# Row shifts of groups 1 and 2 by 32-column products and a VectorE copy, in place of transfers

### What does this kernel compute?

```python
def gat(item, entity, adj, W, a):            # layer 0
    scores = ((item @ W) @ a1)[:, None] + ((entity @ W) @ a2)[None, :]
    e = jnp.where(scores > 0, scores, 0.2 * scores)
    e = jnp.where(adj > 0, e, NEG_BIG)
    return jax.nn.elu(jax.nn.softmax(e, axis=1) @ entity + item)

def gcn(x, adj, U):                          # layer 1
    deg = adj.sum(axis=0)
    return jax.nn.relu(jnp.einsum('ji,jd->id', adj, x) @ U.T / deg[:, None])

h = jnp.maximum(layernorm(x), 0);  x = x + gat(h, entity, adj, W, a)
h = jnp.maximum(layernorm(x), 0);  x = x + gcn(h, adj, U)
```

### What does the change do?

The shifts of groups 1 and 2 (`i < BY_PE`, with `BY_PE = 3`) go the way that those of group 0 went: VectorE writes them into `turn`, TensorE makes one 32-column product for each block into rows 96 to 127 of `w`, and one copy takes these to `bi`. That copy is VectorE's (`copy_shifts`) for groups 1 and 2, at the tile `copy_r`; for group 0 it stays ScalarE's. Groups 3 and 4 keep the transfers. `turn` is prepared for 8 blocks instead of 3. Some entries of the tables of order move by one or a few tiles.

```diff
-    GUARD_TILES = [(4, 8, 10, 11, 11, 15, 15, 18, 18, 19, 20, 24),
-                   (0, 1, 3, 3, 4, 6, 6, 7, 9, 10, 14, 14, 20, 20, 21, 21),
-                   (2, 4, 6, 10, 10, 13, 14, 15, 16, 21, 21, 22, 22, 23, 24, 26),
-                   (4, 10, 13, 13, 14, 14, 16, 17, 17, 17, 19, 19, 19, 22, 23, 24)]
+    GUARD_TILES = [(4, 8, 9, 11, 11, 14, 14, 17, 19, 20, 20, 24),
+                   (1, 1, 3, 4, 4, 6, 6, 7, 9, 10, 12, 14, 19, 20, 21, 21),
+                   (2, 4, 6, 9, 10, 14, 14, 16, 17, 21, 21, 21, 22, 23, 24, 26),
+                   (4, 11, 13, 14, 14, 15, 16, 17, 17, 17, 20, 21, 21, 22, 23, 24)]
...
-        'normalise': (None, 2, 3, 2, 1),
+        'normalise': (None, 2, 3, 1, 1),
...
-        'high': (None, 24, 21, 26, 21),
+        'high': (None, 24, 21, 27, 21),
...
-        'copy_r': (27, 28, 29, 27, None),
-        'centre': (8, 1, 3, None, None),
-        'squared': (27, 25, 28, None, None),
+        'copy_r': (29, 28, 29, 27, None),
+        'centre': (8, 1, 2, None, None),
+        'squared': (25, 26, 28, None, None),
...
-        'scaled': (31, 30, 31, None, None),
-        'centre_0': (1, None, None, None, None),
+        'scaled': (31, 31, 31, None, None),
+        'centre_0': (0, None, None, None, None),
...
-        'variance_0': (8, None, None, None, None),
+        'variance_0': (10, None, None, None, None),
...
-        'reduce_v': (5, None, None, None, None),
+        'reduce_v': (4, None, None, None, None),
...
-        'turn_u': (2, None, None, None, None),
-        'copy_u': (2, None, None, None, None),
+        'turn_u': (3, None, None, None, None),
+        'copy_u': (5, None, None, None, None),
...
-    AHEAD_TILES = (3, 4, 4, 7, 8, 10, 12, 13, 13, 15, 17, 17, 19, 20, 21, 22, 23, 25, 28, 28)
+    AHEAD_TILES = (3, 4, 4, 7, 8, 10, 12, 13, 13, 15, 17, 17, 18, 20, 21, 22, 23, 25, 28, 28)
...
+    BY_PE = 3
...
+        def shift_rows(i):
+
+            nb = GROUPS[i][1] - GROUPS[i][0]
+            if i == 0:
+                return w[96:P, 3, 0:nb * R]
+            return w[96:P, i % 2 * 2:i % 2 * 2 + 2, 0:nb // 2 * R]
...
-                sp.wait_ge(halves_copied, i)
-                if i >= BI_SLOTS:
-                    sp.wait_ge(masked, NC * (i - BI_SLOTS + 1))
+                if i < BY_PE:
+                    continue
+                sp.wait_ge(halves_copied, i - BY_PE + 1)
+                sp.wait_ge(masked, NC * (i - BI_SLOTS + 1))
...
-                if i + 1 < NI:
+                if BY_PE <= i + 1 < NI:
                     if at('copy_r', i, c):
                         copy_halves(i + 1)
...
-            nc.vector.memset(turn[:, 0:3, 29:30], -BIG).then_inc(consts_dve, 1)
+            nc.vector.memset(turn[:, :, 29:30], -BIG).then_inc(consts_dve, 1)
...
-                high, low = (turn[0:R, 0:nb, 30], turn[0:R, 0:nb, 31]) if i == 0 else (halves[0:R, 0:nb], halves[0:R, nb:2 * nb])
+                high, low = (turn[0:R, 0:nb, 30], turn[0:R, 0:nb, 31]) if i < BY_PE else (halves[0:R, 0:nb], halves[0:R, nb:2 * nb])
...
+            def copy_shifts(i):
+
+                nb = GROUPS[i][1] - GROUPS[i][0]
+                dve.wait_ge(shifts_turned, i + 1)
+                if i >= BI_SLOTS:
+                    dve.wait_ge(masked, NC * (i - BI_SLOTS + 1))
+                nc.vector.tensor_copy(bi[96:P, i % BI_SLOTS, 0:nb, :].rearrange("p (h k) c -> p h (k c)", h=2), shift_rows(i)).then_inc(bi_made, 1)
...
+                    if i + 1 < BY_PE and at('copy_r', i, c):
+                        copy_shifts(i + 1)
...
-            def turn_shifts():
-
-                pe.wait_ge(r1_ready, 1)
-                pe.wait_ge(a_copied, 1)
-                nb = GROUPS[0][1] - GROUPS[0][0]
+            def turn_shifts(i):
+
+                pe.wait_ge(r1_ready, i + 1)
+                if i == 0:
+                    pe.wait_ge(a_copied, 1)
+                if i == 1:
+                    pe.wait_ge(vmean_done, 1)
+                    pe.wait_ge(bi_made, 1)
+                if i == 2:
+                    pe.wait_ge(h2_copied, 1)
+                    pe.wait_ge(s_copied, 2)
+                nb = GROUPS[i][1] - GROUPS[i][0]
                 for k in range(nb):
-                    last = nc.tensor.matmul(first_rows()[96:P, k * R:(k + 1) * R], turn[0:R, k, :], ident16[0:R, 0:R],
-                                            start=True, stop=True)
+                    to = shift_rows(i)
+                    if i >= 1:
+                        to = to[:, k // (nb // 2), :]
+                    at_row = (k if i == 0 else k % (nb // 2)) * R
+                    last = nc.tensor.matmul(to[:, at_row:at_row + R], turn[0:R, k, :], ident16[0:R, 0:R], start=True, stop=True)
                 last.then_inc(shifts_turned, 1)
...
-                if c == 0 and i == 0:
-                    pe.wait_ge(bi_made, 1)
-                if c == 0 and i >= 1:
-                    pe.wait_ge(bi_loaded, 32 * i)
+                if c == 0 and i < BY_PE:
+                    pe.wait_ge(bi_made, i + 1)
+                if c == 0 and i >= BY_PE:
+                    pe.wait_ge(bi_loaded, 32 * (i - BY_PE + 1))
...
-                        turn_halves(i + 1)
+                        (turn_shifts if i + 1 < BY_PE else turn_halves)(i + 1)
```

More of the change, by code:

```diff
@@ L706, in copy_halves @@
                 nb = GROUPS[i][1] - GROUPS[i][0]
-                act.wait_ge(halves_turned, i)
-                if i >= 2:
-                    act.wait_ge(bi_loaded, 32 * (i - 1))
+                act.wait_ge(halves_turned, i - BY_PE + 1)
+                if i > BY_PE:
+                    act.wait_ge(bi_loaded, 32 * (i - BY_PE))
                 nc.scalar.activation(half_rows[0:2 * nb, :], across(i)[32:32 + 2 * nb], ACT.Copy).then_inc(halves_copied, 1)
@@ L840, in _ @@
             dve.wait_ge(consts, 2)
-            nc.vector.tensor_scalar(turn[0:R, 0:3, 0:29], ident[0:R, 96:R].unsqueeze(1).to_broadcast([R, 3, 29]), BIG, None, ALU.mult)\
+            nc.vector.tensor_scalar(turn[0:R, :, 0:29], ident[0:R, 96:R].unsqueeze(1).to_broadcast([R, 8, 29]), BIG, None, ALU.mult)\
                 .then_inc(consts_dve, 1)
@@ L973, in row_shifts @@
                 dve.wait_ge(r1_done, i + 1)
-                if i >= 2:
-                    dve.wait_ge(halves_turned, i - 1)
+                if 1 <= i < BY_PE:
+                    dve.wait_ge(shifts_turned, i)
+                if i > BY_PE:
+                    dve.wait_ge(halves_turned, i - BY_PE)
                 whole = neg_t[0:R, 0:nb]
-                high, low = (turn[0:R, 0:nb, 30], turn[0:R, 0:nb, 31]) if i == 0 else (halves[0:R, 0:nb], halves[0:R, nb:2 * nb])
+                high, low = (turn[0:R, 0:nb, 30], turn[0:R, 0:nb, 31]) if i < BY_PE else (halves[0:R, 0:nb], halves[0:R, nb:2 * nb])
                 nc.vector.tensor_scalar(whole, whole, ROUND, ROUND, ALU.add, ALU.subtract).then_inc(r1_rounded, 1)
@@ L1283, in attend @@
                     pe.wait_ge(h2_copied, i - 1)
-                    pe.wait_ge(halves_copied, i)
+                if c == 0 and i >= BY_PE:
+                    pe.wait_ge(halves_copied, i - BY_PE + 1)
                 if c == 0 and i == AHEAD_IN + 1:
@@ L1345, in _ @@
                 mean_v(k)
-            turn_shifts()
+            turn_shifts(0)
             for n, (i, c) in enumerate(TILES):
```

### What does the profiler show before the change?

One profiled execution on the slowest core, in us unless ns is written; L12 is line 12 of the kernel. 1 busy time (PEld: TensorE's weight loads), 2 busy tenths in 40 slices (PEclk: granted clock), 3 DMA queues, 4 the chain that ended last, 5 costly groups with the idle time before them and its releaser, 6 DMA issues.

```text
span 368.8 us, 15455 instructions
## 1 busy us (share of the span) xinstructions
PE 309.3 (84%) x7128; PEld 278.3 (75%) x7128; DVE 297.0 (81%) x401; ACT 267.9 (73%) x394; POOL 119.9 (33%) x120
## 2 busy tenths in 40 slices
PE   1817866677879868989898999999989999999995
PEld 1812755466667757878788998888989999999995
DVE  7899999796999538999987879999989886402964
ACT  2297999979999949999989899997797786101000
POOL 8858888487230561030107112003102010401000
PEclk9965699989999989999999999999999999999999
DMA  8999999999999999999301002000010103510211
GB/s 161 142 110 108 110 108 112 134 109 110 109 114 136 104 108 104 103 102 104 82 2 35 26 25 81 26 23 25 24 42 26 46 27 68 119 31 5 55 34 30
DMA packets 28822, 27.83 MB, mean 75 GB/s; under 512 B 22265, under 2 KB 24121, under 8 KB 28758
## 3 DMA queue, kind: packets, MB, share of 16 engines
q0 software_dynamic: 4752, 16.90, 44.1%
q1 hardware_dynamic: 21846, 9.39, 10.5%
q10 hardware_dynamic: 2160, 0.56, 0.8%
HBM read 74.08 MB, written 3.43 MB: 210 GB/s over the span
## 4 chain that ended last, share of the span: by engine, by line
PE 38%; ACT 30%; DVE 19%; issue 7%; DMA 4%; POOL 1%; SPq 0%; DVEq 0%; ACTq 0%; POOLq 0%
ACT q L783 14%; PE w L1291 12%; ACT arena L765 12%; DVE scratch L938 10%; PE q L1378 9%; PE q L1264 8%; PE w L1378 5%; DVE arena L990 4%; ACT arena L769 3%; DMA bi<-rows_sb 3%; PE w L1187 2%; PE w L1163 1%; PE w L1337 1%; DMA buf_a<-in_L_gnn_a_dram 1%; POOL buf_a L537 1%
## 5 line engine op out<-in xcount | busy, mean ns | idle before, releaser
L1291 PE MATMUL w<-v_sb,arena 128*61 128x65 f32 (+1 forms) x4224 | 157.6, 225 | 1.3 <-ACT arena L769 1.2
L938 DVE CUSTOM_DVE_ANT_0 scratch<-adj_sb,t_row 125x2048 uint8<-125x2048 uint8 x66 | 152.4, 2309 | 1.5
L1291 PEld LDWEIGHTS w<-v_sb,arena 128*64 128x64 f32 (+1 forms) x4224 | 139.6, 138 | 9.3 <-ACT arena L769 2.2
L1264 PE MATMUL q<-bi,adj_sb 128*64 128x125 bf16 (+1 forms) x1664 | 92.7, 224 | 35.5 <-ACT q L783 27.9
L1264 PEld LDWEIGHTS q<-bi,adj_sb 128*64 128x64 fp8e4 (+1 forms) x1664 | 67.5, 108 | 50.7 <-ACT q L783 37.0
L765 ACT ACTIVATE arena<-q,t_col 128x1000 f32<-128x1000 f32 (+2 forms) x101 | 87.6, 873 | 5.5 <-PE q L1264 5.4
L769 ACT ACTIVATE arena<-arena,t 128x1000 f32<-128x1000 f32 (+2 forms) x59 | 64.2, 1088 | 18.6 <-DVE arena L990 17.9
L990 DVE SCALAR_TENSOR_TENSOR arena<-arena,b_col,q 128x1000 f32<-128x1000 f32 (+1 forms) x44 | 52.9, 1210 | 17.6 <-PE q L1264 13.1
L783 ACT ACTIVATE q<-second_row,minus_b 128x750 f32<-128x750 f32 (+1 forms) x49 | 47.8, 976 | 1.1
L783 ACT ACTIVATE q<-arena,minus_b 128x375 f32<-128x375 f32 (+1 forms) x52 | 41.8, 804 | 1.3
L1378 PE MATMUL q<-g_all,adj_sb 124*128 124x129 f16 (+1 forms) x588 | 34.8, 220 | 0.0
(11 more groups left out here) (149 smaller groups left out, 256.2 us busy)
## 6 DMA issues: line engine op xcount, KB each, us to landing
adj_sb<-in_adj_dram POOLq DMA_DIRECT2D x33, 500.0 KB, 42.1
saved_dram<-x_sb SPq DMA_DIRECT2D x6, 193.5 KB, 2.4
t_row<-saved_dram SPq DMA_DIRECT2D x6, 193.5 KB, 2.4
arena<-s_dram SPq DMA_DIRECT2D x2, 500.0 KB, 7.4
out_dram<-v_sb SPq DMA_DIRECT2D x10, 96.0 KB, 1.8
x_sb<-in_x_dram SPq DMA_DIRECT2D x1, 928.0 KB
v_sb<-x_dram SPq DMA_DIRECT2D x1, 768.0 KB, 5.4
v_sb<-n_L_gnn_entity_embs_dram ACTq DMA_DIRECT2D x2, 256.0 KB, 5.8
```

Source lines behind the costliest of these rows:

```text
L938: nc.vector.tensor_tensor_reduce(out=junk[0:R, :], in0=adj_bytes[0:R, b, half], in1=t_row[0:R, half], scale=1.0 / ONE, scalar=0.0, op0=ALU ...
L1264: last = nc.tensor.matmul(q[n % Q_SLOTS][e:e + width, bank, start:start + R], weights, bi[:, i % BI_SLOTS, k, :], start=not ON_ACT[n] and ...
L1291: last = nc.tensor.matmul(att(i)[e0:e1, bank, place_in, :], e[:, k * R + e0:k * R + e1], v_sb[:, c, :], start=(c == 0 and place_in == 0), ...
```

### How fast was the old version?

| | before |
|---|---|
| time, median of 3 runs | 370.57 us (369.89 to 370.92) |
| the profiled execution: its time, its span | 370.7 us, 368.8 us |
| PE (TensorE) busy | 309.3 us (84%) |
| DVE (VectorE) busy | 297.0 us (81%) |
| ACT (ScalarE) busy | 267.9 us (73%) |
| POOL (GpSimd) busy | 119.9 us (33%) |
| chain that ended last | PE 38%, ACT 30%, DVE 19%, issue 7%, DMA 4% |
| share of the chain of the transfer into `bi` | 3% |

### Did it help?

The edit hardly moved the run time (-0.23%).

The kernel after the change takes 369.73 us (median of 12 runs, 368.56 to 371.32) against 370.73 us before in the same rounds (12 runs, 369.89 to 371.6). The ratio is 0.9977, 95% interval 0.9966 to 0.9987: faster by 0.23%, about 1 us, where 5.2 us had been forecast.

A forecast was written before the change was run, and what follows sets the result against it. The prediction took groups 1 and 2 to be held at their start by the transfer into `bi`, then by the Relu. It summed 370.6 - 5.8 (waits) + 0.6 = 365.4 us, range 363.7 to 367.8.

The forecast's parts named there:

- I take off about 0.5 us for that and the moved table entries: Group 1: less slack because VectorE worked on guards during the first wait, plus moved table entries; about 0.5 us off.
- 370.6 - 5.8 + 0.6: Whole kernel: time before, less 5.8 us for both waits, plus 0.6 us of costs, giving 365.4 us.
- the transfers' waits go: Starts of groups 1 and 2: without the transfer into `bi`, the Relu ends TensorE's wait; 5.8 us in all.
- the first wait: Start of group 1: TensorE's first product moves from 75.48 to about 72.25 us, a gain of 3.2 us.
- the second wait: Start of group 2: TensorE's first product moves from 131.18 to about 128.6 us, a gain of 2.6 us.
- the 0.6 us set aside for the copies: Groups 1 and 2: most of each VectorE copy falls into idle time; about 0.3 us may show in each.
- The copies: VectorE copies of 750 and 1000 columns: estimated 0.9 and 1.2 us, should end before the Relus.
- The way to a slower kernel that the forecast named: Groups 1 and 2: copy late, VectorE the limit, wait stays, two copies of about 1 us added: 372.5 us; slower 0.05.
- nothing behind group 2 takes the gain back: Stretches behind the waits: ScalarE and VectorE run by tile, without their own clock, so the gain is kept to the end.

### Why was the prediction wrong?

The kernel was forecast to gain 5.2 us and gained 1.0 (370.73 to 369.73 us). The main cause of the small gain is two numbers of the order table, not the new path of the shifts. They left one guard (a pass of VectorE over half a block of the adjacency, 2.3 us) instead of two on VectorE between `spread`, the operation that asks GpSimd for a power, and `scale2`, the one that needs its answer. In the trace VectorE then idles 1.54 us in group 3 (GpSimd takes 3.75 us, one guard covers 2.3) and 0.77 us in group 1 (GpSimd takes 2.79), where there was no such wait before, and all that follows comes later by as much. With these two numbers alone moved back, the changed kernel took 366.17 us instead of 369.73, that is 1.15% below the kernel before, where the whole change is 0.23% below. The page "TensorE: Matmul & The Clock Gate" of the Trainium skill, in its section "Architectural detail: the array is 16× 32×32, not 1× 128×128", calls VectorE's queue strictly first in, first out. The trace agrees: the guard of 2.28 us that stood behind the waiting operation began only after it, at 221.23, though it was ready, as with the old row of the table it began at 218.67.

Point by point:

- The step that failed: "I take off about 0.5 us for that and the moved table entries". The diff shows a guard leaving tile 13 of group 3, where `scale2` stands, for tile 14 behind it, and one leaving tile 14 of group 1, between `spread` at 12 and `scale2` at 17, for a place ahead of `spread`. What GpSimd's power takes, and what covered it, were in the trace of before (3.75 us, under 2.27 and 2.29 us of guards), and I read neither. The two entries cost 3.6 us by the medians; the traces place 2.3 us of that at the two gaps, 0.46 us at a wait in group 0 that isn't theirs, and leave 0.8 us open. The new tables alone, on the kernel before, made it 3.2 us slower; all the other new entries together helped by 1.2 us (367.52 with all tables as before, 366.34 with two rows only). The forecast's sum, 370.6 - 5.8 + 0.6, doesn't say whether the 0.6 holds this 0.5; with every term that the text names it would be 370.6 - 5.8 + 0.6 - 0.6 + 0.5 = 365.3 us, so this makes no difference to the forecast.
- That the transfers' waits go was right: TensorE's idle time at the two starts fell from 3.94 and 3.13 to 1.26 and 0.50 us, and the Relu ends it now.
- That the first wait is worth 3.2 us was wrong. With the two guard rows as before, the first exponential of group 1 ends 1.9 us earlier (76.92 to 75.03), that of tile 30 only 0.3 us earlier (127.42 to 127.10). Of the 2.9 us that are missing, 0.7 stand at the end of group 0 already (the exponential of its tile 30 ends at 72.14 instead of 71.45): six products of 0.50 us in all and a copy of 0.95 us now stand among the late tiles, for which in each group the forecast had 0.3 us. These 0.7 us come from the new path: with the old tables tile 30 ends at 72.11 with it, and with the new tables but the old path at 71.60. Another 1.6 us are lost inside group 1. VectorE and GpSimd had gone on working through the wait, so they didn't come earlier without it, and ScalarE, which did, waits for them: 0.73 us for GpSimd at 101.77, 1.40 and 0.51 us for VectorE at 119.37 and 125.40, where before it waited 0.7 us in all for VectorE and not for GpSimd. I had seen the guards in the wait and priced them in the same 0.5 us.
- That the second wait is worth 2.6 us was right for the wait itself and left out a term: the clock. The start of group 2 went from 0.3 us earlier (group 1, tile 30) to 4.5 us earlier (group 2, tile 2: 139.44 to 134.96), so 4.2 us. Of these 2.5 us are the wait: the first mask product starts 2.8 us earlier (131.18 to 128.37), and 0.3 of that came from group 1. The other 1.7 us lie between it and VectorE's first tile of group 2, 3.85 us behind it before and 2.16 now: after the 3.13 us of idle time TensorE's granted clock was 0.50, the lower of its two levels (1.2 GHz), from 131 to 133 us, and 0.69 on the mean from 133 to 135; with the new path it stays at 1.00. The three groups of products in between took 3.5 us at the lower clock and take 2.2 now. After the first wait the clock was low too (0.56 and 0.59 from 76 to 80 us), but there it cost nothing that shows, since ScalarE went on at one tile in 1.73 us, as it does at the full clock.
- The forecast, 365.4 us, is close to what the change takes without its two bad entries: 370.6 - 0.3 - 4.2 = 366.1 by the differences of the tiles, 366.2 measured. That is luck in good part: 2.9 us too much for the first wait stand against 1.6 us too little for the second and the 0.6 us set aside for the copies, which leaves 0.7 us.
- The copies: 0.95 and 1.21 us on VectorE against estimates of 0.9 and 1.2, done 2.2 and 4.6 us before the products that need them. With both copies moved to ScalarE the kernel was 0.9 us slower (367.25 against 366.34), so VectorE is the better place for them.
- The way to a slower kernel that the forecast named (the copy comes late, VectorE becomes the limit, the wait stays, 372.5 us) came true in one part: in group 1 the chain of waits now runs over VectorE's guards and GpSimd. The wait did not stay.
- That nothing behind group 2 takes the gain back was right for the path: with the two rows as before the last tiles of group 4 stay 4.3 us earlier.

### What carries over to other kernels?

When one operation asks another engine for a result and a later one in the same queue needs it, count the work between the two against the other engine's time, and do it for every entry that a diff of an order table moves; two reordered pieces of 2.3 us here brought a gain of 1.15% down to 0.23%. Before a wait is counted as gain, look at which engines kept working through it: the stretch behind it moves only by as much as the one that was furthest behind. Look at TensorE's granted clock behind the wait too: where the next tiles hang on TensorE, the end of the slow stretch is a gain of its own, 1.7 us here beside 2.5 us for the wait. And when a good change comes bundled with new tables, time the two apart.

### What did the runs show of the hardware?

- GpSimd's power ahead of `scale2` took 2.8 us on 125x3 elements (group 1), 3.26 on 125x6 (group 2) and 3.75 on 125x8 (group 3), but 1.65 us on 125x8 when it was called again behind group 3; the power ahead of `scale` took 1.65 us on 125x8 each time. All this was so both before and after. What makes the difference was not tried.
- A guard of VectorE takes 2.28 us nearly everywhere, but the second of group 1 took 3.14 us before (at 74.68) and 3.15 after (at 75.40), and the first of group 2 3.11 after (at 132.96) against 2.28 before (at 136.20). The cause was not looked for.
- After idle times of 3.94 and 3.13 us TensorE's granted clock was down to 0.50 to 0.69 for about 4 us; after 1.26 and 0.50 us of idle time at the same places it stayed at 1.00. The eight mask products of a tile took 1.02 us at 0.50 and 0.62 us at 1.00.
